# The last expert layer: a one-hot dispatch and combine by matmul replaced by rows fetched and added by index

### What does this kernel compute?

```python
capacity = int(CAP_FACTOR * T / E)          # 608 / 8 = 76
probs = jax.nn.softmax(xf @ W_sw + b_sw, axis=-1)
pmax = jnp.max(probs, axis=-1)
routes = jnp.argmax(probs, axis=-1)
xs = xf * (pmax / pmax)[:, None]
onehot = jax.nn.one_hot(routes, E, dtype=jnp.int32)
pos = jnp.cumsum(onehot, axis=0) - 1
pos_tok = jnp.take_along_axis(pos, routes[:, None], axis=1)[:, 0]
keep = pos_tok < capacity
buf = zeros((E, capacity + 1, D)).at[routes, where(keep, pos_tok, capacity)].set(xs)[:, :capacity]
h_ = _gelu(jnp.einsum('ecd,edf->ecf', buf, W1) + b1[:, None, :])   # 256 -> 1024
expert_out = jnp.einsum('ecf,efd->ecd', h_, W2) + b2[:, None, :]   # 1024 -> 256
gathered = expert_out[routes, jnp.minimum(pos_tok, capacity - 1)]
final = jnp.where(keep[:, None], gathered, xs)
h = h + final
```

### What was edited?

Per expert, the numbers of its 76 tokens are worked out by one small matmul of one-hot slots (`PICK`) with token numbers and factors (`CARRY`), as indices in `source`. The normed tokens are written to memory (`rows_to_memory`). GpSimd fetches an expert's 76 rows by index, ScalarE scales them, TensorE transposes them and VectorE copies them into `XS`. The expert's output is added to the result in memory by index, after the rows of `H`, with the kept tokens added, have been stored there. Each addition waits for the one before it. The loop is written out, and weights go through three buffers. In the diff, lines taken out are left out where the kernel above shows them.

```diff
+        RING = 3
+        PICK = V[:, :, :].rearrange("p g n -> p (g n)")[:, 0:NT * CAP].rearrange("p (g n) -> p g n", g=NT)
+        CARRY = flatO[:, 0:2 * NT * E].rearrange("p (g a e) -> p g a e", g=NT, a=2)
+        YE = hT[0:CAP, 2:4, 0:D]
+        in_first = [sem(f"in_first{b}") for b in range(RING)]
+        in_second = [sem(f"in_second{b}") for b in range(RING)]
...
+            v.tensor_tensor(CARRY[:, :, 0, :], R(4), wide(token[:, 0:NT]), ALU.mult)
+            v.tensor_tensor(CARRY[:, :, 1, :], R(4), wide(r(6)), ALU.mult).then_inc(sem(s + "carry"), 1)
             v.wait_ge(sem(s + "cum"), 1)
             L(v.tensor_tensor(R(7), R(4), bank[7][0:P, 64:64 + NT * E].rearrange("p (g e) -> p g e", g=NT), ALU.mult))
             L(v.tensor_reduce(r(1), R(7), AX, ALU.add))
-            v.tensor_scalar(r(2), r(1), float(CAP), None, ALU.is_le)
-            L(v.tensor_tensor(r(7), r(0), r(1), ALU.add))
-            L(v.tensor_tensor(r(4), r(7), r(2), ALU.mult))
-            L(v.tensor_scalar(r(4), r(4), -1.0, None, ALU.add))
+            L(v.tensor_scalar(r(7), r(1), -1.0, None, ALU.add))
+            v.tensor_tensor(PICK, slot_id[:, 0:CAP].unsqueeze(1).to_broadcast([P, NT, CAP]),
+                            r(7).unsqueeze(2).to_broadcast([P, NT, CAP]), ALU.is_equal).then_inc(sem(s + "pick"), 1)
+            L(v.tensor_scalar(r(2), r(1), float(CAP), None, ALU.is_gt))
+            L(v.tensor_tensor(r(5), r(2), r(6), ALU.mult))
+            v.wait_ge(sem(s + "mapped"), 1)
+            L(v.tensor_scalar(owner[0:CAP, 0, 0:E], bank[6][0:CAP, 0:E], 0.0, nobody[0:CAP, 0:1], ALU.is_equal, ALU.mult))
+            v.scalar_tensor_tensor(source[0:CAP, 0:E], bank[6][0:CAP, 0:E], -1.0, owner[0:CAP, 0, 0:E], ALU.add, ALU.add)\
+                .then_inc(sem(s + "known"), 1)
+            v.tensor_copy(owner[0:CAP, 1, 0:E], bank[6][0:CAP, E:2 * E]).then_inc(sem(s + "known"), 1)
             for g in range(NT):
                 n = rows_of(g)
...
+                v.scalar_tensor_tensor(H[0:n, g, :], X[0:n, g, :], r(5)[0:n, g:g + 1], H[0:n, g, :],
+                                       ALU.mult, ALU.add).then_inc(sem(s + "kept"), 1)
...
+            keep_busy(pe, 4, 4)
+            pe.wait_ge(sem(s + "carry"), 1)
+            pe.wait_ge(sem(s + "pick"), 1)
             for g in range(NT):
...
+                last = pe.matmul(bank[6][0:CAP, 0:2 * E], PICK[:, g, :], CARRY[:, g].rearrange("p a e -> p (a e)"),
+                                 start=(g == 0), stop=(g == NT - 1))
+            last.then_inc(sem(s + "mapped"), 1)
+            keep_busy(pe, 4, 18)
+
+            def turn(e):
+                pe.wait_ge(sem(s + "scaled"), e + 1)
+                if e >= 2:
+                    pe.wait_ge(sem(s + "xt"), e - 1)
+                for c in range(C):
+                    last = pe.transpose(bank[6 + e % 2][:, c * P:c * P + CAP], XG[e][0:CAP, c * P:(c + 1) * P],
+                                        ident[0:CAP, 0:CAP])
+                last.then_inc(sem(s + "rows_turned"), 1)
...
+            def hidden(e):
+                pe.wait_ge(in_first[e % RING], 16 * (e // RING + 1))
+                pe.wait_ge(sem(s + "xt"), e + 1)
+                if e >= 2:
+                    pe.wait_ge(sem(s + "gelu"), e - 1)
...
+            def product(e):
+                pe.wait_ge(in_second[e % RING], 16 * (e // RING + 1))
+                pe.wait_ge(sem(s + "gelu"), e + 1)
+                if e >= 2:
+                    pe.wait_ge(sem(s + "ys_free"), e - 1)
...
+            turn(0)
+            hidden(0)
+            turn(1)
+            for e in range(E):
+                if e + 1 < E:
+                    hidden(e + 1)
+                if e + 2 < E:
+                    turn(e + 2)
+                product(e)
...
+            def scaled(e):
+                if e == 0:
+                    a.wait_ge(sem(s + "known"), 2)
+                a.wait_ge(*fed(e))
+                a.activation(XG[e][0:CAP, :], XG[e][0:CAP, :], ACT.Copy, scale=owner[0:CAP, 1, e:e + 1])\
+                    .then_inc(sem(s + "scaled"), 1)
+
+            scaled(0)
+            scaled(1)
...
+            def rows_turned(e):
+                v.wait_ge(sem(s + "rows_turned"), e + 1)
+                if e >= 2:
+                    v.wait_ge(sem(s + "hid"), 2 * (e - 1))
+                v.tensor_copy(XS[:, e % 2, :, 0:CAP], bank[6 + e % 2][:, 0:C * P].rearrange("p (c n) -> p c n", c=C)[:, :, 0:CAP])\
+                    .then_inc(sem(s + "xt"), 1)
+
+            def out(e):
+                v.wait_ge(sem(s + "ys"), e + 1)
+                if e >= 2:
+                    v.wait_ge(sem(s + "summed"), 16 * (e - 1))
+                v.scalar_tensor_tensor(YE[:, e % 2, :], bank[4 + e % 2][0:CAP, 0:D], 1.0 / GELU_IN,
+                                       b2all[0:CAP, e, :], ALU.mult, ALU.add).then_inc(sem(s + "ys_free"), 1)
...
+        def switch_pool(p):
+            s = "L3f_"
+            p.wait_ge(sem(s + "known"), 2)
+            p.wait_ge(sem("sparse_rows"), 16 * 4)
+
+            def gather(e):
+                i = TS + e
+                p.wait_ge(in_gather[i % 2], 16 * (i // 2))
+                p.indirect_dma_start(XG[e][0:CAP, :], None, x_rows[:, :],
+                                     bass.IndirectOffsetOnAxis(ap=source[0:CAP, e:e + 1], axis=0)).then_inc(in_gather[i % 2], 16)
+
+            for e in range(4):
+                gather(e)
+            for e in range(E):
+                if e + 4 < E:
+                    gather(e + 4)
+                if e == 0:
+                    p.wait_ge(stored, 16 * NT)
+                else:
+                    p.wait_ge(sem(s + "summed"), 16 * e)
+                p.wait_ge(sem(s + "ys_free"), e + 1)
+                p.indirect_dma_start(t["out"][:, :], bass.IndirectOffsetOnAxis(ap=source[0:CAP, e:e + 1], axis=0),
+                                     YE[:, e % 2, :], None, compute_op=ALU.add).then_inc(sem(s + "summed"), 16)
+            p.wait_ge(sem(s + "summed"), 16 * E)
...
+            def first_w(e):
+                sp.dma_start(wE[e % RING][:, 0:CUT], t["ffn3"][e, :, 0:CUT]).then_inc(in_first[e % RING], 16)
+
+            def second_w(e):
+                sp.dma_start(wE[e % RING][:, CUT:EXP1], t["ffn3"][e, :, CUT:EXP1]).then_inc(in_second[e % RING], 16)
+
+            for e in range(2):
+                first_w(e)
+            for e in range(2):
+                second_w(e)
+            rows_to_memory(sp, "L3f_")
+            sp.wait_ge(*fed(1))
+            first_w(2)
+            second_w(2)
             for g in range(NT):
-                sp.wait_ge(sem("L3f_final"), g + 1)
+                sp.wait_ge(sem("L3f_kept"), g + 1)
                 sp.dma_start(t["out"][tile(g), :], H[0:rows_of(g), g, :]).then_inc(stored, 16)
+            for e in range(RING, E):
+                sp.wait_ge(sem("L3f_hid"), 2 * (e - RING + 1))
+                sp.wait_ge(sem("L3f_b1s"), e - RING + 1)
+                first_w(e)
+                sp.wait_ge(sem("L3f_ys"), e - RING + 1)
+                second_w(e)
             sp.wait_ge(stored, 16 * NT)
...
-    t["out"] = nc.dram_tensor("out_dram", (TOK, D), F32, kind="ExternalOutput").ap()
+    t["out"] = nc.dram_tensor("out_dram", (TOK + P, D), F32, kind="ExternalOutput").ap()
```

More of the change, by code:

```diff
@@ L90, in build @@
         sd = sb("sd", [P, 8])
-        own = sb("own", [P, 2])
         warm = sb("warm", [P, 11])
@@ L116, in build @@
         slot_id = sb("slot_id", [P, TOK])
-        slot_own = sb("slot_own", [P, E])
         i32 = hT[:, 0, :].bitcast(mybir.dt.int32)
@@ L218, in build @@
         in_deep = [sem(f"in_deep{j}") for j in range(4)]
-        in_out = [sem("in_out0"), sem("in_out1")]
         consts = sem("consts")
@@ L1639, in sparse_sync @@
             whole = (NT - 1) * P
[L1640 to L1643, removed]
+            rows_to_memory(sp, "L0f_")
             sp.wait_ge(sem("sparse_owners"), 1)
@@ L1657, in sparse_sync @@
                 sp.dma_start(part_of[0:TOK - whole, NT - 1, :], sums[i][whole:TOK, :]).then_inc(in_back[n], 16)
[L1659 to L1667, removed]
-        GELU_IN = 2.0 ** 0.5 / 1.41421
+        GELU_IN = 2.0 ** 0.5 / 1.41421
+        RING = 3
[4 more added lines that the diff above has]
+        in_second = [sem(f"in_second{b}") for b in range(RING)]
         def switch_w(b):
@@ L1674, in switch_w, with fed @@
                     w[:, n + F1:n + F1 + F1 * D].rearrange("p (f n) -> p f n", f=F1))
+        def fed(e):
+            i = TS + e
+            return in_gather[i % 2], 16 * (i // 2 + 1)
         def switch_vector(v):
@@ L1685, in switch_vector @@
             L(v.tensor_tensor(r(6), r(3), r(5), ALU.mult))
-            L(v.scalar_tensor_tensor(R(5), R(4), float(CAP), over_groups(iotaE), ALU.mult, ALU.mult))
-            L(v.tensor_reduce(r(0), R(5), AX, ALU.add))
+            v.tensor_tensor(CARRY[:, :, 0, :], R(4), wide(token[:, 0:NT]), ALU.mult)
+            v.tensor_tensor(CARRY[:, :, 1, :], R(4), wide(r(6)), ALU.mult).then_inc(sem(s + "carry"), 1)
```

(148 more changed lines are left out.)

### What did one profiled run look like?

How to read it: one execution, slowest core, us unless ns; L and a number is a source line. 1 busy time by engine, 2 the same in 40 slices (tenths; PEclk the granted TensorE clock), 3 DMA queues, 4 the chain that set the end, 5 groups by cost and what they waited for, 6 DMA issues and landing times.

```text
span 991.3 us, 21798 instructions
## 1 busy us (share of the span) xinstructions
PE 928.6 (94%) x8924; PEld 799.5 (81%) x8942; DVE 485.4 (49%) x1269; ACT 443.1 (45%) x987; POOL 78.4 (8%) x116
## 2 busy tenths in 40 slices
PE   8988889999999989999999999999898998989997
PEld 6567677699999956579999999976788986765886
DVE  2389655311111134575555555545578883735212
ACT  0379574121111123557777776643155654322331
POOL 5200100223232120000000000010000001000000
PEclk9979989999999999699999999999799999869999
DMA  8000230578888620412111222000301200132672
GB/s 306 17 3 4 102 140 26 205 263 313 323 321 306 224 61 2 169 47 86 70 37 67 85 85 86 2 1 1 128 5 60 90 1 1 18 93 115 203 261 72
DMA packets 30619, 109.00 MB, mean 110 GB/s; under 512 B 12628, under 2 KB 19840, under 8 KB 24436
## 3 DMA queue, kind: packets, MB, share of 16 engines
q1 hardware_dynamic: 27264, 103.24, 28.6%
q0 software_dynamic: 3264, 4.46, 2.1%
HBM read 101.89 MB, written 5.80 MB: 109 GB/s over the span
## 4 chain that ended last, share of the span: by engine, by line
PE 78%; DVE 12%; issue 3%; DMA 3%; ACT 3%; SPq 0%; POOL 0%; DVEq 0%; ACTq 0%
PE banks L869 13%; PE banks L855 12%; PE banks L1516 11%; PE banks L1528 5%; PE banks L1067 4%; PE banks L365 3%; PE banks L1751 3%; PE banks L1765 3%; PE banks L1084 3%; PE banks L309 3%; DVE hT L674 2%; PE banks L395 2%; PE banks L1868 2%; PE banks L749 1%; PE banks L446 1%
## 5 line engine op out<-in xcount | busy, mean ns | idle before, releaser
L869 PE MATMUL banks<-parts 128*128 128x256 f32 (+1 forms) x1080 | 140.3, 282 | 0.0
L869 PEld LDWEIGHTS banks<-parts 128*128 128x128 f32 (+1 forms) x1080 | 132.6, 184 | 1.2 <-DVE parts L960 0.7
L855 PE MATMUL banks<-parts 128*128 128x304 f32 x864 | 132.4, 302 | 0.8 <-DVE parts L351 0.7
L855 PEld LDWEIGHTS banks<-parts 128*128 128x128 f32 x864 | 122.7, 189 | 1.7 <-issue 1.2
L1516 PE MATMUL banks<-RO,arena 128*128 128x128 f32 x952 | 111.5, 275 | 0.0
L1516 PEld LDWEIGHTS banks<-RO,arena 128*128 128x128 f32 x952 | 110.1, 192 | 0.8
L960 DVE TENSOR_TENSOR parts<-feat,parts 128x304 fp32r<-128x304 f32 x144 | 67.9, 475 | 85.0 <-ACT parts L917 85.0
L309 PE MATMUL banks<-busy_x,busy_w 128*128 128x512 bf16 x376 | 101.4, 406 | 2.5 <-issue 0.8
L1594 DVE TENSOR_TENSOR hT<-banks,RO 128x512 f32<-128x512 f32 (+1 forms) x34 | 21.2, 625 | 142.8 <-ACT RO L1562 142.8
L916 ACT ACTIVATE feat<-banks,arena 128x304 f32<-128x304 f32 x144 | 74.0, 514 | 33.4 <-PE banks L855 33.3
L309 PEld LDWEIGHTS banks<-busy_x,busy_w 128*128 128x128 bf16 x394 | 39.9, 105 | 43.6 <-issue 10.0
(11 more groups left out here) (300 smaller groups left out, 1419.5 us busy)
## 6 DMA issues: line engine op xcount, KB each, us to landing
arena<-ffn_dram SPq DMA_DIRECT2D x17, 1792.0 KB, 7.4
arena<-ffn_dram SPq DMA_DIRECT2D x8, 2052.0 KB, 7.8
arena<-ffn_dram SPq DMA_DIRECT2D x17, 896.0 KB
arena<-ffn_dram SPq DMA_DIRECT2D x8, 1028.0 KB, 5.0
arena<-ffn_dram SPq DMA_DIRECT2D x8, 1024.0 KB, 4.9
arena<-ffn_dram SPq DMA_DIRECT2D x8, 770.0 KB, 4.5
wA<-attn_dram SPq DMA_DIRECT2D x4, 1024.0 KB, 8.4
arena<-patches_dram SPq DMA_DIRECT2D x6, 432.0 KB, 6.0
```

What stands on the lines that cost most here:

```text
L855: last = pe.matmul(bank[2 * (k % 2) + half][:, 0:HT], w[:, k % 2, c, :], xx[:, c, x], start=(c == 0 and n == 0), stop=(c == C - 1 and n == 2))
L869: last = pe.matmul(y_bank(g), hid[:, k % 2, tile(g)], w[:, k % 2, :], start=(f == 0 and g % 2 == 0 and p == 0), stop=(f == nf - 1 and p == 2),
```

### How fast was the old version?

| what | us |
|---|---|
| median of 3 timed runs | 987.48 |
| lowest and highest of them | 985.60, 989.66 |
| profiled execution, its own time | 993.06 |
| profiled execution, span of its instructions | 991.3 |
| TensorE (PE) busy in the span | 928.6 (94%) |
| VectorE (DVE), ScalarE (ACT), GpSimd (POOL) busy | 485.4, 443.1, 78.4 |
| last layer's switch, from the ranks' matmul to the end | 904.9 to 991.3 |

### What was predicted before the run?

The prediction took TensorE, without a gap from 920.5 to 983.6 us, to set the switch layer's end. Gains of 7, 6 and 3 us sum to 16 us; with 3 us allowed for slow additions and late fetches it gave 974 us, 967 to 985.

### Faster or slower?

The kernel now needs 0.63% more time.

| what | before | changed |
|---|---|---|
| median of 20 timed runs, us | 988.58 | 997.45 |
| time against the kernel before | 1 | 1.0063, 95% interval 1.0038 to 1.0088 |
| profiled execution: span, us | 991.3 | 990.8 |
| its stretch from the end of the ranks' matmuls to the end, us | 85.4 | 90.8 |
| TensorE busy, whole span, us | 928.6 | 914.6 |

The kernel became slower by 0.63%, about 6 us, where 14 us less were forecast. The ratio is that of the means of the runs within 1.5% of the fastest of the same kernel, while the two medians are of all runs. The two spans are equal although the times are not: the profiled executions differ by 6 us ahead of the end of the last layer's ranks (905.95 us before, 899.96 us after).

What follows compares the result with a forecast made beforehand.

Steps and rivals of the forecast that it cites:

- its allowance of 3 us: In the loop: 3 us set against the gains for additions in series behind the weight stream and fetches that land late.
- the rounded gains of 7, 6 and 3 us: Ahead of the first hidden product 7 us, in the loop 6 us, after the last product 3 us; sum 16 us.
- The loop loses the combine and gains small transposes, 6 us in all: In the loop: seven combines of 1.19 us go, 8.3 us; transposes of about 0.3 us each come in, 2 us.
- The weights kept up, as forecast: In the loop: one expert's weights, 2.05 MB per 7.3 us, need 281 GB/s, under the earlier layer's streaming rate.
- The first hidden product starts 7.5 us after the ranks, 7 us earlier than before: Before the loop: indices 2.6 us, quiet fetch 3.0, scaling, transposing and copying about 1.5; 7.5 us in place of 14.6.
- The products in the loop cost what they cost before: In the loop: an expert's products stay at 3.53 and 3.46 us; only the combine of 1.19 us goes.
- A quiet addition takes 3.7 us, less for 76 rows than for 128: Addition by index after the last product: 3.7 us unloaded; an addition of 76 rows is smaller than one of 128.
- The serial chain binds only while weights stream, and the last three additions catch up: In the loop: additions take 9.3 us behind weights, above TensorE's 7.3; only the first five experts have weights still streaming.
- its sign of a slower kernel: Additions at their worst, 10.8 us, through all eight experts: 86 us and over from 925 us, kernel 1010 us; slower 0.07.
- After the last output there is one addition and nothing else: After the last product: bias 0.4 us and one addition 3.7 us replace 7.7 us; gain 3 us.

### Why was the prediction wrong?

The main cause: the work that the change removes was saved, but two costs that the prediction left out or mis-sized gave back more.

- The fetches and additions of 76 rows split into small packets, and the additions, in series, became the chain that ends last. With 80 rows in each and nothing else changed, the stretch from the ranks (the matmuls that count each token's place in its expert) to the end fell from 90.8 to 83.55 us, and the time from 1.0063 to 0.9987 of the kernel before.
- TensorE's granted clock fell behind the pause in which the first rows are fetched. With 14 fillers more in that pause (matmuls whose result nobody reads, 32 instead of 18) and nothing else changed, the stretch fell to 84.8 us and the time to 0.9996 of the kernel before.

With both edits the time was 0.9895 of the kernel before (0.9855 to 0.9934), about 10 us less, and the stretch 76.7 us.

Where the terms went, in us after the end of the ranks' matmuls. The predicted column is the prediction's terms, not rounded, without its allowance of 3 us; in the rounded gains of 7, 6 and 3 us its last line would be 69.4:

| event | predicted | changed kernel | with 32 fillers and 80 rows |
|---|---|---|---|
| first hidden product starts | 7.5 | 9.8 | 9.8 |
| last product ends | 64.3 | 75.2 | 67.6 |
| last addition starts | 64.7 | 80.9 | 68.9 |
| end of the span | 68.4 | 90.8 | 76.7 |

So the changed kernel lost 2.3 us ahead of the first product, 8.6 us in the loop, 5.2 us between the last product and the last addition, and 6.2 us behind the start of that addition.

- *The loop loses the combine and gains small transposes, 6 us in all.* Right in kind, 1 us too much. The combine's matmuls did leave TensorE: an expert takes it 8.17 us before (955.61 to 963.78) and 7.12 us after (956.80 to 963.92 in the run with both edits), with 0.13 us of transposes on the chain. But the prediction counted seven combines of 1.19 us ahead of the end of the last product (983.60 us), and six lie there. The seventh ran behind it, in the 1.7 us in which VectorE prepared the last one. TensorE's two last lines ahead of that wait, in the kernel before:

```profile
979.97 3.62 PE L1765 MATMUL banks<-arena,hT 128*76 128x256 f32 x16
983.23 1.54 PE L1779 MATMUL banks<-parts 76*128 76x256 f32 x10
```

From the first hidden product to the end of the last product it was 63.1 us before (920.52 to 983.60) and 57.8 us with both edits (916.58 to 974.37), 5.3 us less. The weights kept up, as forecast: from 930 to 975 us TensorE was busy throughout in the changed kernel. (An expert's weights are 2052 KB, 2.10 MB, which at 7.3 us need 288 GB/s; the prediction has 2.05 MB and 281 GB/s.)

- *The first hidden product starts 7.5 us after the ranks, 7 us earlier than before.* The mechanism was right, the size was off by 2.3 us. The indices were known 2.8 us after the ranks, where 2.6 were forecast, and scaling, transposing and copying took the 1.5 us of the forecast. The term that was mis-sized is the fetch: 5.18 us instead of 3.0. GpSimd's first fetch instruction took 2.73 us, the later ones 1.1 us.
- *The products in the loop cost what they cost before.* This step failed first. The forecast took 3.53 us for each hidden product, a duration at full clock. In the new order TensorE idles 2.84 us for the fetch, the granted clock goes from 1.00 to 0.50 behind it, and the first two hidden products take 7.08 us each. That is 7.1 us more. With more fillers in the pause the two took 3.77 us each.
- *A quiet addition takes 3.7 us, less for 76 rows than for 128.* This failed as well, and in the direction of the argument: fewer rows were slower. 76 rows took 320 packets, 244 under 512 B, and 5.0 to 5.3 us; 80 rows took 96 packets and 3.2 us; the 128 rows behind the forecast had taken 144 packets and 3.7 us. The Trainium skill ("DMA: Bandwidth & Descriptors", "Rules for kernel authors") asks for an outermost dimension that is a multiple of 16, so that all 16 transfer engines take part. The runs agree with the advice, 5.0 us against 3.2 us; what they show of the reason is the number of packets.
- *The serial chain binds only while weights stream, and the last three additions catch up.* The worry was named, but given 3 us. The first four took 6.2 to 9.2 us, no longer than the 9.3 us that the forecast took for them; the last three that could be followed to their landing took 5.0 to 5.3 us each and caught up too little, so the last one started 5.2 us after its output was ready. With the additions sent to two arrays in turn, which leaves the outputs of every second expert out of the result, it started 0.9 us after, and 4.0 us came off the stretch in the trace; the timed runs (1.0051 of the kernel before, against 1.0063) do not show it. With 80 rows the series stays, and the lag is about 1 us: behind the last output, the series costs something only because each addition is long. What the prediction named as its sign of a slower kernel, additions of 10.8 us through all eight experts, did not come; the kernel became slower without it.
- *After the last output there is one addition and nothing else.* One term was missing: GpSimd, as the last engine at work, drains for 4.14 us after the last addition has landed (986.4 to 990.5 us). In the kernel before SyncE waits for the last store and drains for 0.01 us; GpSimd drains there too, for 6.35 us, but from 830.9 us on, far ahead of the end. With the changed kernel's last wait moved from GpSimd to SyncE the drain started earlier but still ended 2 us after the landing. In the trace that gave back 2.3 us, which the timed runs are too coarse to show (1.0075, 1.0044 to 1.0107). How much of the 4.1 us could be had back stays open.

The run with both edits (76.7 us) is 8.3 us above the sum of 68.4 us. The drain is 4.1 us of it, and 2.3 us lie ahead of the first hidden product. There it is the fillers that TensorE still works at, until 915.94 us, when the rows have been scaled by 914.7 us; with 80 rows alone the first product started 8.8 us after the ranks.

### What carries over to other kernels?

When rows are sent by index, count the packets of a transfer of the size that you will use, and pad the rows to a size that does not split (here 76 rows did, 80 and 128 did not, and no other number was tried); a price from a transfer with more rows is no upper bound. Ask of every new wait ahead of a TensorE stage what the granted clock will be behind it, and price that stage at the lower level where the wait is not filled. The engine that is to see the last transfer land should be priced with what it still does after that, its drain included.

### What did the runs show of the hardware?

- An addition by index of 76 rows of 1 KB moved in 320 packets and took 5.0 to 5.3 us in quiet queues; of 80 rows in 96 packets and 3.2 us; of 128 rows in 144 packets and 3.7 to 4.1 us.
- The first fetch by index of this layer took GpSimd 2.55 to 2.73 us in the changed kernel and all five variants, the following ones 0.9 to 1.1 us; in the earlier layer the first one took 1.19 us. Why was not tried.
- The busy time of such an instruction is not the transfer's: GpSimd was busy for 1.8 us, the rows had landed 5.0 to 9.2 us after the issue. The Trainium skill ("Perfetto Trace Analysis", "DMA Instruction — SWDGE (GPSIMD)") says the same: the profiled end is the end of descriptor generation, not of the movement.
- GpSimd's drain at the end of the program took 4.14 us when it began behind the last landing (the changed kernel and four variants), and 7.67 us, to 2 us behind the landing, when it began earlier (one variant).
- The part of the kernel ahead of the last layer's ranks, whose work is nearly the same in all of them, ended between 899.96 and 909.2 us in the seven profiled executions.
